# Moving the scan carries to another engine, and reordering waits and copies, in an FFT-attention and state-space kernel

## The diff under test

ScalarE takes the eight carry copies of a chunk, as Copy activations in place of VectorE's `reduce_max` over one element. The first half of a scan waits for its product last, after its other waits. In the out stage of the first layer ScalarE copies its third bank before the high halves of the next points, and GpSimd makes the row differences in two parts.

```diff
 # out stage, ScalarE
                 def body(j, par):
                     out_minus(j, 0)
                     out_minus(j, 1)
+                    out_minus(j, 2)
                     if not is_last(j):
-                        act.wait_ge(s_ob.sem, s_ob.at(b, j * 4))
                         points_high(s_pf, s_hf, j + 1, 1 - par)
-                    out_minus(j, 2)
 # out stage, GpSimd
+                with pool.Fori(2, NJ) as j:
+                    pool.wait_ge(s_pf.sem, s_pf.at(b, j))
+                    steps(j, 0, 6)
+                    pool.wait_ge(vf.sem, vf.at(b, j * OUT_STEP - OUT_STEP + FORM))
+                    steps(j, 6, 4)
 # state-space layer, ScalarE
+            def carry_out(c, k):
+                if c is None:
+                    return
+                g, h = gh(k)
+                act.wait_ge(s_scan.sem, s_scan.at(c, k + 1))
+                nc.scalar.activation(carry[:, h, 4 * g:4 * (g + 1)].unsqueeze(2), hid[:, k % 4, :, CH - 1:CH], ACT.Copy).then_inc(s_cout.sem, 1)
             def body(s):
                 t, c, f, qf = s[:4]
                 q = 1 - qf
+                carry_out(t, 7)
                 front_xn(s)
                 decay_psum(c, q, 0)
                 decay(c, q, 1)
                 b_psum(c, 1)
+                carry_out(c, 0)
                 decay_psum(c, q, 1)
...
                 front_exp(f, qf)
                 front_log(f, qf)
+                carry_out(c, 5)
                 decay_psum(c, q, 6)
                 decay(c, q, 7)
                 b_psum(c, 7)
+                carry_out(c, 6)
                 decay_psum(c, q, 7)
 # state-space layer, VectorE
-                dve.wait_ge(s_m.sem, s_m.at(c, k + 1))
-                dve.wait_ge(s_da.sem, s_da.at(c, k + 1))
-
                 dve.wait_ge(s_ysum.sem, s_ysum.at(c, k - 3))
                 if not fresh:
                     dve.wait_ge(s_cout.sem, s_cout.at(c, k - BL + 1))
+                dve.wait_ge(s_da.sem, s_da.at(c, k + 1))
+                dve.wait_ge(s_m.sem, s_m.at(c, k + 1))
...
-            def carry_out(c, k):
-                if c is None:
-                    return
-                g, h = gh(k)
-                dve.wait_ge(s_scan.sem, s_scan.at(c, k + 1))
-                nc.vector.reduce_max(carry[:, h, 4 * g:4 * (g + 1)], hid[:, k % 4, :, CH - 1:CH], AX.X).then_inc(s_cout.sem, 1)
...
                 times_du(c, q, 0)
-                carry_out(t, 7)
                 scan(c, 0, s.fresh_core)
                 times_du(c, q, 1)
-                carry_out(c, 0)
                 scan(c, 1, s.fresh_core)
```

More of the change, by code:

```diff
@@ L597, in layer0 @@
         vq = count("s_dve_qk_link", NJ * QK_STEP + 1)
-        s_sp = count("s_row_steps", 2 * NJ - 1)
+        s_sp = count("s_row_steps", 3 * NJ - 2)
         vf = count("s_dve_out_link", NJ * OUT_STEP)
@@ L1197, in body @@
                     if not is_last(j):
-                        form(vf, at0, j + 1, s_pf, s_lf, j + 1, n_steps=j + NJ + 1)
+                        form(vf, at0, j + 1, s_pf, s_lf, j + 1, n_steps=2 * j + NJ + 2)
                     dve.wait_ge(vf.sem, vf.at(b, at0[0]))
@@ L1982, in image, with steps @@
             def image(b):
-                def steps(j):
-                    xrows = lambda r0, n_: xpad[:, bass.ds(j * 8 + r0, n_), :].rearrange("p r w -> p (r w)")
-                    nc.gpsimd.tensor_tensor(usual.steps[:, 0:10 * WP], xrows(2, 10), xrows(0, 10), ALU.subtract).then_inc(s_sp.sem, 1)
+                def steps(j, r0=0, n_rows=10):
+                    xrows = lambda r_, n_: xpad[:, bass.ds(j * 8 + r_, n_), :].rearrange("p r w -> p (r w)")
+                    nc.gpsimd.tensor_tensor(usual.steps[:, r0 * WP:(r0 + n_rows) * WP], xrows(r0 + 2, n_rows), xrows(r0, n_rows), ALU.subtract).then_inc(s_sp.sem, 1)
                 pool.wait_ge(s_of.sem, s_of.at(b, NK))
[L1989 to L2000, removed]
+                pool.wait_ge(s_pq.sem, s_pq.at(b, 1))
+                steps(1)
+                with pool.Fori(2, NJ) as j:
+                    pool.wait_ge(s_pq.sem, s_pq.at(b, j))
+                    steps(j)
+                pool.wait_ge(s_pq.sem, s_pq.at(b, NJ))
+                steps(0)
+                pool.wait_ge(s_pf.sem, s_pf.at(b, 1))
+                steps(1, 0, 6)
+                steps(1, 6, 4)
+                with pool.Fori(2, NJ) as j:
+                    pool.wait_ge(s_pf.sem, s_pf.at(b, j))
+                    steps(j, 0, 6)
+                    pool.wait_ge(vf.sem, vf.at(b, j * OUT_STEP - OUT_STEP + FORM))
+                    steps(j, 6, 4)
             with pool.Fori(0, B) as b:
@@ L2346, in _ @@
         def _(act):
-            credit(act, s_xn, s_xc, s_sz, s_row, s_sp, s_t0, s_da, s_e1)
+            credit(act, s_xn, s_xc, s_sz, s_row, s_sp, s_t0, s_da, s_e1, s_cout)
             act.wait_ge(s_w, 16 * NW)
@@ L2459, in body @@
                 b_psum(c, 2)
+                carry_out(c, 1)
                 decay_psum(c, q, 2)
@@ L2464, in body @@
                 front_z(f, qf)
+                carry_out(c, 2)
                 nc.scalar.preload_act_table_set("natural_log_exp_and_others")
@@ L2469, in body @@
                 front_rows(f)
+                carry_out(c, 3)
                 decay_psum(c, q, 4)
@@ L2473, in body @@
                 b_psum(c, 5)
+                carry_out(c, 4)
                 decay_psum(c, q, 5)
@@ L2491, in _ @@
         def _(dve):
-            credit(dve, s_delta, s_m, s_p0, s_scan, s_cout, s_yg, s_img)
+            credit(dve, s_delta, s_m, s_p0, s_scan, s_yg, s_img)
             nc.vector.memset(ident[:, :], 0.0).then_inc(s_cst, 1)
@@ L2577, in body @@
                 times_du(c, q, 0)
-                carry_out(t, 7)
                 scan(c, 0, s.fresh_core)
                 times_du(c, q, 1)
-                carry_out(c, 0)
                 scan(c, 1, s.fresh_core)
                 times_du(c, q, 2)
-                carry_out(c, 1)
                 gate(t, qf, 0)
@@ L2588, in body @@
                 times_du(c, q, 3)
-                carry_out(c, 2)
                 scan(c, 3, s.fresh_core)
                 times_du(c, q, 4)
-                carry_out(c, 3)
                 image(s)
@@ L2595, in body @@
                 times_du(c, q, 5)
-                carry_out(c, 4)
                 scan(c, 5, s.fresh_core)
                 times_du(c, q, 6)
-                carry_out(c, 5)
                 scan(c, 6, s.fresh_core, lambda: front_delta(f, qf))
                 times_du(c, q, 7)
-                carry_out(c, 6)
                 scan(c, 7, s.fresh_core)
```

## What the kernel has to compute

```python
xt = conv1d(xs)                      # 4 taps, causal
xc = silu(xt)
dt, Bm, Cm = split(xc @ W_xproj)
delta = softplus(dt @ W_dt + b_dt)
A = -exp(A_log)
def step(hs, inp):                   # per pixel, 256 channels x 16 states
    d_t, B_t, C_t, u_t = inp
    dA = exp(d_t[:, :, None] * A)
    h_new = dA * hs + (d_t * u_t)[:, :, None] * B_t[:, None, :]
    y_t = einsum('bdn,bn->bd', h_new, C_t)
    return (h_new, y_t)
y = (ys + xc * D_param) * silu(z)
out = y @ W_out                      # added to the layer's input
```

## Baseline

| | |
|---|---|
| median of 3 runs | 22731.9 us (22729.21 to 22734.57) |
| profiled execution | 22739.75 us, its span 22737.9 us |
| VectorE busy | 19692.8 us, 87% |
| TensorE busy | 20299.5 us, 89% |
| ScalarE busy | 13558.1 us, 60% |
| GpSimd busy | 13079.7 us, 58% |
| from 10200 to 22738 us: VectorE, TensorE, GpSimd busy | 12271.77, 11258.38, 11689.25 of 12538 us |

### Profiler output for the unedited kernel

One profiled execution on the slowest core, in us unless ns is written; L12 is line 12 of the kernel. 1 busy time (PEld: TensorE's weight loads), 2 busy tenths in 40 slices (PEclk: granted clock), 3 DMA queues, 4 the chain that ended last, 5 costly groups with the idle time before them and its releaser, 6 DMA issues.

```text
span 22737.9 us, 318013 instructions
## 1 busy us (share of the span) xinstructions
PE 20299.5 (89%) x97601; PEld 11581.1 (51%) x97601; DVE 19692.8 (87%) x25881; ACT 13558.1 (60%) x20743; POOL 13079.7 (58%) x4861
## 2 busy tenths in 40 slices
PE   4989898999999989899899899899899899899898
PEld 3777777777777777533333333333333333333333
DVE  4767676767676767799999999999999999999999
ACT  2424242424242424377777777777777777777777
POOL 0000000000000000399999999999999999999998
PEclk7999999999999999999999999999999999999999
DMA  2131323232323231444444444444444544544544
GB/s 95 67 112 68 111 70 109 73 106 76 103 78 101 77 101 64 139 169 173 195 170 172 194 172 170 195 172 169 196 171 169 198 169 169 198 169 169 198 169 167
DMA packets 1136132, 3206.91 MB, mean 141 GB/s; under 512 B 345770, under 2 KB 617531, under 8 KB 850107
## 3 DMA queue, kind: packets, MB, share of 16 engines
q1 hardware_dynamic: 1135546, 3199.60, 38.6%
HBM read 2900.83 MB, written 298.46 MB: 141 GB/s over the span
## 4 chain that ended last, share of the span: by engine, by line
PE 35%; DVE 12%; issue 7%; DMA 2%; ACT 2%; DVEq 1%; ACTq 0%; SPq 0%; POOL 0%; POOLq 0%
PE yp L2303 17%; PE pj L2259 8%; DVE hid L2536 5%; DVE hid L2528 5%; PE pj L2318 2%; PE pj L2276 2%; PE pj L2267 2%; PE yp L2295 2%; PE pj L2288 1%; DVE delta L2572 1%; DMA img<-x 1%; DMA bc<-bc_rows 1%; ACT xn L2399 1%; DVE carry L2544 0%; ACT L2406 0%
## 5 line engine op out<-in xcount | busy, mean ns | idle before, releaser
L2637 POOL TENSOR_TENSOR hid<-hid,bc 128x2048 f32<-128x2048 f32 x2048 | 7813.8, 3815 | 673.6 <-DVE carry L2544 667.7
L2303 PE MATMUL yp<-hid,ident 128*128 128x512 f32 x16384 | 7347.3, 597 | 190.8 <-POOL hid L2637 189.6
L1986 POOL TENSOR_TENSOR work<-xpad 128x1320 f32 (+1 forms) x248 | 740.6, 2986 | 8670.7 <-DVE work L1028 4927.1
L2303 PEld LDWEIGHTS yp<-hid,ident 128*128 128x128 f32 x16384 | 3040.6, 189 | 4401.9 <-issue 3971.1
L2528 DVE TENSOR_TENSOR_SCAN hid<-da,carry,t 128x512 f32<-128x512 f32 x3968 | 4860.0, 1266 | 111.0 <-DVE carry L2544 7.9
L2536 DVE TENSOR_TENSOR_SCAN hid<-t,carry,hid 128x512 f32<-128x512 f32 x3968 | 4830.6, 1259 | 20.5 <-ACT t L2374 20.5
L1748 ACT ACTIVATE work<-bk 128x256 f32<-128x256 f32 (+2 forms) x3696 | 1625.4, 482 | 4349.8 <-PE bk L1367 4106.6
L2630 POOL TENSOR_TENSOR hid<-bc,du 128x1024 f32<-128x1024 f32 x2048 | 4100.0, 2002 | 199.5 <-PE yp L2303 163.1
L2374 ACT ACTIVATE t<-delta,v_a 128x512 f32<-128x512 f32 x4096 | 2660.6, 681 | 1664.0 <-DVE hid L2536 1660.9
L2259 PE MATMUL pj<-xn,w_x 128*128 128x512 f32 x4096 | 2293.3, 712 | 1103.8 <-ACT xn L2399 1055.0
L2385 ACT ACTIVATE t<-bc 128x1024 f32<-128x1024 f32 x2048 | 2094.6, 1023 | 1373.7 <-DVE hid L2528 1311.1
(11 more groups left out here) (314 smaller groups left out, 21574.2 us busy)
## 6 DMA issues: line engine op xcount, KB each, us to landing
bc<-bc_rows SPq DMA_DIRECT2D x1024, 2048.0 KB, 7.2
work<-in_shift_d SPq DMA_DIRECT2D x256, 512.0 KB, 4.5
work<-in_x SPq DMA_DIRECT2D x256, 256.0 KB, 3.0
work<-in_x SPq DMA_DIRECT2D x128, 512.0 KB, 5.2
xpad<-in_x SPq DMA_DIRECT2D x32, 2048.0 KB, 12.2
gated<-work SPq DMA_DIRECT2D x256, 256.0 KB, 2.4
region<-gated SPq DMA_DIRECT2D x256, 256.0 KB, 2.8
region<-heads SPq DMA_DIRECT2D x1024, 64.0 KB, 2.3
```

The source lines that it names most:

```text
L2303: m = nc.tensor.matmul(yp[:, h, :], ident[:, :], hid[:, k % 4, n, :], start=False, stop=(g == G - 1 and n == 3), skip_group_check=True)
L2637: nc.gpsimd.tensor_tensor(hid[:, k % 4, :, :], hid[:, k % 4, :, :], bc[:, g, 1, :, :], ALU.mult).then_inc(s_hc.sem, 1)
```

## Expected

VectorE and TensorE were taken to bind together in the state-space layer, and TensorE's own queue in the convolution stage once its wait went. 22732 + 300 - 90 gave about 22940 us, range 22780 to 23080 us.

## On the chip

The edit cost 1.3% of the run time.

The changed kernel takes 23027.7 us (median of 3 runs, 23026.07 to 23036.13) against 22731.9 us: 1.0131 times, 95% interval 1.0117 to 1.0145, or 296 us slower. The two layers went opposite ways. The first scan of the state-space layer started at 9503.7 us before and at 9364.9 us after, 139 us earlier. From there to the last scan that starts from a carry it took 13198.5 us before (to 22702.2) and 13623.7 us after (to 22988.6): 425 us more, 1.66 us for each of 256 chunks.

What follows compares the result with a forecast made beforehand.

Steps and rivals of the forecast that it cites:

- The late xn closes a loop of 1.2 us a chunk, 300 us: State-space layer: xn 1.5 us later delays output projection, image addition, scans 4 to 7 and next xn; 256 chunks.
- the forecast's way to the faster side: State-space layer: TensorE regains the delay before the output projection; VectorE's 150 us and the 90 us count, 22490 us; faster 0.15.
- VectorE saves 0.6 us a chunk, ahead of the image addition: State-space layer: carry copies and some work of waits leave VectorE between product and scan, mostly in scans 0 to 3.
- a saving ahead of the addition turns into waiting: State-space layer: what VectorE saves before the image addition is spent waiting there, so nothing was counted for it.
- The convolution stage saves 90 us: Second convolution stage: third copy first, VectorE reaches the low halves 1.3 us earlier; 0.75 us, times 15 steps and 8 images.
- The split row differences change nothing: Convolution stage: GpSimd's row differences in two parts have slack, so 0 us was counted for them.
- The strongest rival, that eight copies crowd ScalarE: State-space layer: copies of 0.2 us each make ScalarE's decays and copies late; posed with the follow-up runs, no chance given.

## Afterwards

### Why the prediction was right in direction and low in size

**The main cause.** ScalarE works its queue in order. The copy of carry 7 was put ahead of the normalisation xn and waits for the end of the chunk's last scan, so xn starts about 1.5 us later. xn feeds TensorE's queue up to the output projection, the image addition on VectorE awaits that projection, and the last scans follow the addition: a closed loop, lengthened in every chunk. With the copy put behind xn the changed kernel took 22611.4 us instead of 23027.7. With nothing but a wait for that scan added ahead of xn, the kernel before took 23152.9 us instead of 22733.1. The wait costs some 420 us, and the move of the copies costs nothing.

**The late xn closes a loop of 1.2 us a chunk, 300 us: right as a mechanism, too small.** The state-space layer lost 425 us from its first to its last scan, 1.66 us a chunk. The step that failed is "less the slack it costs 1.2 us a chunk", which took 1.5 us of delay less 0.25 us of slack and nothing else. The loop can be measured piece by piece in each trace. Mean us over the 240 chunks that could be followed; "bare wait" is the kernel before with the wait ahead of xn, the last two columns are the changed kernel with the old order of waits, and with the copy of carry 7 behind xn:

| piece of the loop | before | after | bare wait | old order | copy behind xn |
|---|---|---|---|---|---|
| end of scan 7 to start of xn | -1.27 | 0.21 | 0.20 | 0.21 | -1.27 |
| start of xn to first matmul on it | 0.94 | 0.95 | 0.96 | 0.95 | 0.94 |
| from there to the output projection | 24.67 | 24.76 | 25.05 | 24.80 | 24.51 |
| output projection | 1.98 | 1.98 | 1.98 | 1.98 | 1.98 |
| its end to the image addition | 0.41 | 0.23 | 0.23 | 0.23 | 0.25 |
| addition to the end of the next scan 7 | 24.44 | 24.74 | 24.45 | 24.45 | 24.74 |
| whole loop | 51.17 | 52.87 | 52.86 | 52.62 | 51.15 |

The start of xn was sized well: 1.5 us later was forecast, 1.48 is measured. The slack at the addition was put at 0.25 us and was 0.18. What was missing is mainly the order of waits: with the product's wait last, the stretch from the addition to the end of scan 7 is 0.30 us longer, and nearly all of it goes when the old order is put back; that kernel took 22973.8 us, 0.21 us a chunk less. TensorE's stretch is 0.09 us longer. Together 1.48, 0.01, 0.09 and 0.30, less 0.18, make 1.70 us, which is what the loop grew by; over all 256 chunks, the starts of images included, it is the 1.66 us above. TensorE regained nothing of the delay before the output projection, which was the forecast's way to the faster side.

TensorE also runs at a lower clock behind its longer stand, and less of that reaches the output projection than the matmul times suggest. Over 15000 to 20000 us a matmul of the input projection takes 742 ns after and 714 before, which with 16 of them is 0.45 us a chunk, while the stretch grew by 0.09. Part of the difference was probably waiting before: TensorE's weight loads for the z projection stood for ScalarE's xc, which they hardly do after. So its queue was not quite unbroken. The rows are of before (twice) and of after:

```profile
L2259 PE MATMUL pj<-xn,w_x 128*128 128x512 f32 x1552 | 871.0, 714 | 417.8 <-ACT xn L2399 405.6 <-ACT xn L2397 12.1
...
L2267 PEld LDWEIGHTS pj<-xn,w_z 128*128 128x128 f32 x384 | 67.6, 188 | 119.0 <-ACT xc L2406 71.6 <-issue 47.4
...
L2269 PEld LDWEIGHTS pj<-xn,w_z 128*128 128x128 f32 x376 | 71.0, 189 | 91.0 <-issue 88.7 <-ACT xc L2415 2.3
```

With the bare wait, where these matmuls take 760 ns, the stretch is 0.38 us longer. That kernel's loop so grew by 1.69 us with no change in the order of waits.

The granted clock of the same 5000 us agrees. This is the windows view, of before, of after, of the kernel with the bare wait, and of after with the copy behind xn (busy us of PE, PEld, DVE, ACT, POOL; granted clock as a share of 2.4 GHz; DMA share, GB/s):

```profile
15000.00:20000.00 5000.00, 4495.96 (x9685) 1793.29 (x9684) 4901.06 (x5135) 3790.01 (x5426) 4669.28 (x1745) 0.96 0.46 179
```

```profile
15000.00:20000.00 5000.00, 4387.56 (x9377) 1764.00 (x9376) 4725.95 (x4222) 3746.29 (x6007) 4512.03 (x1689) 0.95 0.43 173
```

```profile
15000.00:20000.00 5000.00, 4410.51 (x9381) 1770.69 (x9381) 4767.27 (x4973) 3679.91 (x5258) 4523.60 (x1690) 0.93 0.44 174
```

```profile
15000.00:20000.00 5000.00, 4442.83 (x9692) 1761.68 (x9692) 4862.50 (x4359) 3866.09 (x6205) 4656.82 (x1743) 0.98 0.45 179
```

The clock is lowest where TensorE stands longest for xn: one such wait is 5.73 us (521.7 in 91 times) with the bare wait, 4.87 us after (443.1 in 91), 4.31 us before (405.6 in 94) and 3.45 us with the copy behind xn (321.2 in 93). In the two kernels with the copies on ScalarE a part of the stand lies further ahead: TensorE stands 154.8 and 161.7 us for GpSimd's products there, against 66.1 before and 50.4 with the bare wait. The Trainium skill, TensorE: Matmul & The Clock Gate, Part 1 ("What's actually happening"), says that the array's clock passes at half rate by default and that activity releases it. The trace of the kernel before agrees: the eight matmuls behind a stand of 3.94 us took 5.39 us, and the next eight of the same projection, with none ahead of them, 3.60 us:

```profile
15039.68 3.60 PE L2259 MATMUL pj<-xn,w_x 128*128 128x512 f32 x8
```

**VectorE saves 0.6 us a chunk, ahead of the image addition: half of it, and lost again behind.** It was to come from eight copies of 152 ns and from waits worked off between product and scan. The copies were hidden: they start 0.09 us before the product has ended, and the gap from product to scan is 0.03 or 0.21 us with the copy in it and 0.03 or 0.21 us without it, with the same order of waits; only ahead of the gate and of the addition did they take 0.13 us a chunk together. The new order makes the gap 0.13 us in every block, a gain of 0.08 us each in blocks 0, 1 and 3 and a loss of some 0.1 us each in blocks 5 to 7, which stand in the loop. With the loop open the two sides can be read from the table: VectorE starts the addition 0.32 us sooner after scan 7 (26.41 us for 26.73) and then takes 0.30 us longer. It comes out even: the changed kernel with the copy behind xn took 22611.4 us, and the first layer's part alone 22605.0. The forecast's further claim, that a saving ahead of the addition turns into waiting, held: putting the old order back gave up 0.24 us of it in blocks 0, 1 and 3, and the kernel became 54 us faster all the same. Its way to the faster side, 22490 us, was not to be had: even with the loop open the time was 22611 us.

**The convolution stage saves 90 us: right, and low.** Alone it saved 128 us. The forecast took 0.75 us a step out of TensorE's wait of 0.84 us for the low halves; the step shrank by 1.02 us, 18.09 to 17.07. The wait did go entirely, and TensorE's own queue is what binds, as forecast. The rest lies at the same place: without a wait the ninety matmuls start 0.16 us before the recorded end of the twelve ahead of them (9226.99 against 9223.54 and 3.61), where before they started 0.84 us behind it. A stand of 0.84 us in the profile was thus worth 1.00 us.

**The split row differences change nothing: consistent, not isolated.** They ran only together with ScalarE's new order. In the changed kernel's trace VectorE takes the differences up at 9231.30, and their second part, started at 9227.12, took 1.31 us, so it was there 2.87 us early.

**The strongest rival, that eight copies crowd ScalarE,** falls twice: the loss is there with no copy moved (23152.9 us), and gone with all eight moved (22611.4 us). The late decays at block 3 (VectorE stands 83.6 us for them in 5000 us) appear with the bare wait too, at 72.1 us, and shrink to 15.2 us with the copy behind xn.

The total forecast was 22940 us, 208 us slower; 296 was measured. The two sizing errors, 125 us too little in the state-space layer and some 40 too little in the saving, partly cancel, and that they do is luck.

### What to carry to other kernels

An instruction moved to an idle engine brings its wait along, and in an in-order queue everything behind it waits too. Before moving one, ask what that queue would do next and whether it needs the same event: at seven blocks the next decays did, at the eighth xn did not, and that one place cost 420 us. And read from the timeline whether the instruction costs its engine anything: a short one that overlaps the end of its neighbour inside a wait that has to be served anyhow costs nearly nothing where it stands: here 0.13 us of 1.2 us a chunk.

### What the runs showed of the hardware that was not expected

- The order of waits ahead of an instruction moves its start by 0.1 us either way. With the product's wait first the scan starts 0.03 or 0.21 us behind the product, with it last 0.13 us always. VectorE's queue has additions of 40 ns for two of the wait targets, in blocks 0 to 3 (1016 and 988 times). In the kernel before they start 0.04 and 0.13 us behind the product's end, which fits the 0.21 us; in the changed kernel they start 1.8 to 1.9 us ahead of it and cost nothing. Why a wait that stands last takes 0.13 us where another order reaches 0.03 stays open.
- A delay ahead of TensorE can cost more than itself. With the bare wait xn came 1.47 us later, 0.18 us of slack was used up, and still the loop grew by 1.69 us, as TensorE's stretch to the output projection took 0.38 us more; its matmuls behind the longer stand took 760 instead of 714 ns on the mean. That the clock is all of the 0.38 us is argued, not shown: in the changed kernel, with 742 ns, the same stretch grew by 0.09 us. The changed kernel with the copy behind xn has the fastest of these matmuls, 657 ns, at a granted clock of 0.98, and yet gains no time from it, as VectorE then binds (4862.5 of 5000 us busy).
- A wait in front of TensorE that the profile gives as 0.84 us was worth 1.00 us once it was gone, as matmuls that do not wait start 0.16 us before the recorded end of the ones ahead.
- ScalarE's copy of 4 elements a partition takes 204 ns, VectorE's took 152. The Trainium skill, VectorE: DVE Perf Modes, section on the TRN2 errata, gives 224 cycles plus one per element at 1.2 GHz for a ScalarE instruction from SBUF, by which an estimate is 190 ns; the trace agrees within 14 ns.
